# Gate and up projections of the FFN by seven products over all 1024 tokens of a core

## What was changed

Gate and up now follow the pattern of the recurrence's projections. The first two feature blocks are done directly (8 groups of 16 matmuls). The other 62 gate blocks and 62 up blocks are 62 quartets, gate and up of a pair of blocks in turn, of seven products of 8 matmuls over all 1024 tokens. VectorE forms the five sums of the tokens once, and for each quartet the five sums of weights and four of results; ScalarE copies two partial results of each quartet and does Silu of the gate quartets. The weights of gate and up are loaded and freed of the zero point once. The hidden features of token half 0 stay in `hh[0]`; those of half 1 go by 1 KB a partition through `hs` to DRAM (`hidden1`) and come back as `hh[1]` in 8 transfers, as soon as the down projection of half 0 can start; the normalised tokens of half 1 go the same way. The down projection takes its weights in single blocks from 5 buffers.

```diff
+BANK = (1, 3, 5, 0, 2, 4)
+FIRST = tuple((b, s, h) for h in range(2) for b in range(2) for s in range(2))
+G_FIRST = NTT * 4
+N_GROUPS = G_FIRST + len(FIRST)
+NFQ = KI - 2
...
+            for ic in range(KI):
+                sy.wait_ge(s_vo, vo_h1(ic))
+                sy.dma_start(out=d_hh[ic], in_=hs[ic % 4][:]).then_inc(s_sp[ic % 4], 16)
+            sy.wait_ge(s_vo, VO_DN)
             sy.dma_start(out=bc[:], in_=d_dsc.broadcast_to([128, D])).then_inc(s_bc, 16)
+            sy.wait_ge(s_mm, MM_DN)
...
+            for c in range(8):
+                sy.dma_start(out=hh[1][:, 8 * c:8 * c + 8, :],
+                             in_=d_hh[8 * c:8 * c + 8].rearrange("k p n -> p k n")).then_inc(s_hr, 16)
...
+            for r in range(NFQ):
+                w1, w2 = 4 + 2 * r, 5 + 2 * r
+                f_bank_free(r, "C11", r % 2)
+                t.wait_ge(s_of, w1 + 1)
+                t.wait_ge(s_xc, 52)
+                product(r % 2, lambda k: wb[fslot(w1)][:, k, :], xl[S2], True)
+                if r >= 1:
+                    f_finish_q(r - 1)
+                f_bank_free(r, "C22", 2 + r % 2)
+                t.wait_ge(s_of, w2 + 1)
+                product(2 + r % 2, lambda k: wb[fslot(w2)][:, 8 + k, :], xl[S3], True)
+                if r >= 1:
+                    f_finish_p(r - 1)
+                t.wait_ge(s_cb, CB_FFN + 5 * r + 1)
+                t.wait_ge(s_cp, CP_FFN + 2 * r + 1)
+                product(r % 2, lambda k: fc[r % 2][0][:, k, :], xl[B22], False)
+                t.wait_ge(s_cb, CB_FFN + 5 * r + 2)
+                t.wait_ge(s_cp, CP_FFN + 2 * r + 2)
+                product(2 + r % 2, lambda k: fc[r % 2][1][:, k, :], xl[B11], False)
+                f_bank_free(r, "G", 4 + r % 2)
+                t.wait_ge(s_cb, CB_FFN + 5 * r + 3)
+                product(4 + r % 2, lambda k: fc[r % 2][2][:, k, :], xl[S1], True)
...
             for tc in range(2):
-                tiles_in(4 * (tc + 1))
-                off = tc * FFN_BLOCKS
-                for ic in range(KI):
-                    for s in range(2):
-                        t.wait_ge(s_of, off + 2 * ic + s + 1)
-                        g = g_gu(tc, ic, s)
-                        w = w_gu(tc, ic, s)
-                        group_free(g)
-                        for k in range(16):
-                            ins = t.matmul(psA[:, bank(g), :], wf[w % NF][:, k, :], xln[tc][k // 8][:, k % 8, :],
-                                           start=(k == 0), stop=(k == 15))
-                        ins.then_inc(s_mm, 1)
...
+                if tc == 1:
+                    t.wait_ge(s_hr, 16 * 8)
                 for dg in range(4):
...
+                    last = 4 if tc == 1 and dg == 3 else 0
+                    for b in range(16 - last):
+                        t.wait_ge(s_of, 2 * KI + tc * 64 + dg * 16 + b + 1)
+                        if b == 15:
+                            t.wait_ge(s_vo, VO_DN)
                         for j in range(4):
-                            part(j, p)
+                            down(tc, dg, b, j)
...
+            for r in range(NFQ):
+                if r >= 1:
+                    f_g(r - 1)
+                f_wsum(r, 2)
+                if r >= 1:
+                    f_c11(r - 1)
+                    f_piece(r - 1, "C11")
+                f_wsum(r, 3)
+                f_wsum(r, 4)
+                f_e(r)
+                if r >= 1:
+                    f_c22(r - 1)
+                    f_piece(r - 1, "C22")
+                if r + 1 < NFQ:
+                    take_off(6 + 2 * r)
+                    take_off(7 + 2 * r)
+                    f_wsum(r + 1, 0)
+                f_piece(r, "C12")
+                if r + 1 < NFQ:
+                    f_wsum(r + 1, 1)
+                else:
+                    take_down(0)
+                f_piece(r, "C21")
...
             v.wait_ge(s_bc, 32)
+            for j in range(4):
+                v.wait_ge(s_sp[j], KI * 4)
             for tc in range(2):
...
+                    for b in range(16):
+                        take_down(tc * 64 + dg * 16 + b + 3)
```

More of the change, by code:

```diff
@@ L21 @@
 NB = 6
-NF = 6
+NDN = 5
 PF, PZG, PZ, PGA, PGB = range(5)
@@ L55, in by_scalar, with mm_at, cs_at, cs @@
     return q_kind(q) in (PF, PZG, PGA)
-def mm(q, name):
[L61 to L67, removed]
-MM_OUT = ND + 7 * NQ
[L75 to L80, removed]
+def mm_at(base, n, q, name):
+    if name in ("N7", "N6"):
+        if q == n - 1:
+            return base + 5 + 7 * q + (1 if name == "N7" else 2)
+        return base + 5 + 7 * q + (2 if name == "N7" else 4)
+    if q == 0:
+        return base + 1 + ("M3", "M4", "M5", "M2", "M1").index(name)
+    return base + 5 + 7 * (q - 1) + {"M3": 1, "M4": 3, "M5": 5, "M2": 6, "M1": 7}[name]
+def cs_at(base, n, q, name):
+    if name == "E":
+        return base + 1 + (4 * q - 1 if q else 0)
+    if q == n - 1:
+        return base + 1 + 4 * q + {"G": 1, "C11": 2, "C22": 3}[name]
+    return base + 1 + 4 * q + {"G": 1, "C11": 2, "C22": 4}[name]
+def mm(q, name):
+    return mm_at(ND, NQ, q, name)
+def cs(q, name):
+    return cs_at(0, NQ, q, name)
+MM_OUT = ND + 7 * NQ
 AO, VO = [], []
@@ L103, in d_vo, with first_count, fm, fs @@
     return sum(DIRECT[i][2] == PZ for i in range(g + 1))
-FFN_GROUPS = 2 * KI + 16
-G_FFN = NTT * 4
-N_GROUPS = G_FFN + 2 * FFN_GROUPS
+BANK = (1, 3, 5, 0, 2, 4)
[3 more added lines that the diff above has]
+NFQ = KI - 2
+MM_FFN = MM_OUT + N_GROUPS
+MM_DN = MM_FFN + 7 * NFQ
+CS_FFN = 4 * NQ
+CB_FFN = 5 * NQ
+CP_FFN = 2 * NQ
+AO_FFN = AO_END + 4
+VO_FFN = VO_END + G_FIRST + 4
+VO_DN = VO_FFN + 2 * NFQ
+BANK_DN = (0, 2, 4, 1, 3, 5)
 def g_out(tt, dc):
     return tt * 4 + dc
[L117 to L152, removed]
+def first_count(d):
+    return d // 2 + 1
+def fm(r, name):
+    return mm_at(MM_FFN, NFQ, r, name)
+def fs(r, name):
+    return cs_at(CS_FFN, NFQ, r, name)
+def ao_f(r):
+    return AO_FFN + 4 * (r // 2)
+def vo_f(r):
+    return VO_FFN + 4 * (r // 2)
+def dn(tc, dg, j):
+    return tc * 16 + dg * 4 + j
+def vo_h1(ic):
+    if ic < 2:
+        return VO_END + G_FIRST + 3 + ic
+    return vo_f(ic // 2 * 2 - 1) + (1 if ic % 2 == 0 else 4)
 def vs(n, i):
@@ L220, in build_program @@
     bc = at("bc", [128, D], F32, 196)
-    gas = [at(f"gas{j}", [128, 512], F32, 176 + 2 * j) for j in range(3)]
-    wf = wb + [at(f"wf{j}", [128, 16, 128], BF16, 186 + 4 * j) for j in range(2)]
-    wd = [b[:].rearrange("p a c -> p (a c)") for b in wf]
+    wd = [b[:].rearrange("p a c -> p (a c)") for b in wb + [at("wd4", [128, 16, 128], BF16, 192)]]
     M = 204
@@ L245, in build_program @@
     s_w = [sem(f"s_w{j}") for j in range(4)]
-    s_wf = [sem(f"s_wf{j}") for j in range(NF)]
+    s_wd = [sem(f"s_wd{j}") for j in range(NDN)]
     s_wo = sem("s_wo")
@@ L250, in build_program @@
     s_st = sem("s_st")
+    s_sp = [sem(f"s_sp{j}") for j in range(4)]
+    s_xl = sem("s_xl")
+    s_hr = sem("s_hr")
+    s_xr = [sem(f"s_xr{j}") for j in range(4)]
     s_mm = sem("s_mm")
     s_ss = sem("s_ss")
-    s_pair = sem("s_pair")
+    s_rd = sem("s_rd")
     s_tr = sem("s_tr")
@@ L391, in _ @@
                 g.dma_start(out=wo_k(k), in_=d_wo[k]).then_inc(s_wo2, 16)
-            for tc in range(2):
-                for ic in range(KI):
-                    for s in range(2):
[L395 to L398, removed]
+            g.wait_ge(s_cb, 5 * NQ)
+            g.wait_ge(s_mm, mm(NQ - 1, "M4"))
+            for w, (b, s, h) in enumerate(FIRST[:4]):
+                g.dma_start(out=wb[fslot(w)][:], in_=d_gu[b, s]).then_inc(s_w[fslot(w)], 16)
+            for r in range(NFQ):
+                for b in range(2):
+                    w = 4 + 2 * r + b
+                    if r < 2:
+                        g.wait_ge(s_mm, MM_OUT + G_FIRST + 4 + 2 * r + b + 1)
+                    elif b == 0:
+                        g.wait_ge(s_mm, fm(r - 2, "M4"))
+                        g.wait_ge(s_cb, CB_FFN + 5 * (r - 1))
+                    g.dma_start(out=wb[fslot(w)][:], in_=d_gu[2 + r // 2 * 2 + b, r % 2]).then_inc(s_w[fslot(w)], 16)
+            for n in range(128):
+                tc, dg, b = n // 64, n // 16 % 4, n % 16
+                if n in (0, 2):
+                    r = NFQ - 2 + n // 2
+                    g.wait_ge(s_cb, CB_FFN + 5 * (r + 1))
+                    g.wait_ge(s_mm, fm(r, "M4"))
+                elif n == 4:
+                    g.wait_ge(s_mm, fm(NFQ - 1, "M3"))
+                elif n >= NDN:
+                    p = n - NDN
+                    if p % 16 == 15:
+                        g.wait_ge(s_mm, MM_DN + dn(p // 64, p // 16 % 4, 3) + 1)
+                    else:
+                        g.wait_ge(s_rd, p // 16 * 15 + p % 16 + 1)
+                dst = wd[n % NDN]
+                g.dma_start(out=dst, in_=d_dn[dg, b].rearrange("p a c -> p (a c)")).then_inc(s_wd[n % NDN], 16)
         @block.tensor
@@ new lines, in _ @@
+            tiles_in(4)
+            for d, (b, s, h) in enumerate(FIRST):
```

(243 more changed lines are left out.)

124 lines of the change are left out of this document (54 added, 70 removed).

## What the kernel has to compute

```python
xn = rmsnorm(x, rms_w)                                   # D = S = 2048
gate = silu(xn @ Wga.T) * (xn @ Wgb.T)
f = sigmoid(xn @ Wf.T + bf)
z = (xn @ Wz.T) * sigmoid(xn @ Wzg.T)
h = scan(h = f * h + z)                                  # over the sequence
x = layernorm(x + (gate * h) @ Wout.T + bout + x)
# FFN, I = 8192, 8-bit weights with zero point 128
g = x @ ((gate_w - 128) * gate_scale[:, None]).T
u = x @ ((up_w - 128) * up_scale[:, None]).T
y = (silu(g) * u) @ ((down_w - 128) * down_scale[:, None]).T
x = layernorm(x + y)
```

## Baseline

| | before |
|---|---|
| median of 3 runs | 2306.06 us (2304.66 to 2717.9) |
| the profiled execution's time | 2305.57 us |
| span of its slowest core | 2304.0 us |
| TensorE (PE) busy | 2245.5 us, 97% |
| VectorE (DVE) busy | 1087.2 us, 47% |
| ScalarE (ACT) busy | 363.9 us, 16% |
| GpSimd (POOL), which issues the weight loads, busy | 313.5 us, 14% |
| HBM read, written | 279.04 MB, 8.39 MB |
| mean granted TensorE clock, by core | 0.993 to 0.996 |

### Profiler output for the unedited kernel

How to read it: one execution, slowest core, us unless ns; L and a number is a source line. 1 busy time by engine, 2 the same in 40 slices (tenths; PEclk the granted TensorE clock), 3 DMA queues, 4 the chain that set the end, 5 groups by cost and what they waited for, 6 DMA issues and landing times.

```text
span 2304.0 us, 29483 instructions; the slowest of 8 cores (2301.2 to 2304.0 us)
## 1 busy us (share of the span) xinstructions
PE 2245.5 (97%) x10680; PEld 1025.8 (45%) x10680; DVE 1087.2 (47%) x1641; ACT 363.9 (16%) x519; POOL 313.5 (14%) x534
## 2 busy tenths in 40 slices
PE   4999999999999989999999999999999999999997
PEld 2444444444444434444444444444444444444443
DVE  4577887666666657623333322333433333332333
ACT  3324222222222210100100100000220010010001
POOL 0000000011011100011111211111112121111110
PEclk9999999999999999999999999999999999999999
DMA  9556454666656652344444444444554444444444
GB/s 255 95 112 127 83 90 85 109 101 103 108 100 103 103 135 74 110 155 148 155 154 149 154 154 139 156 155 147 193 192 154 155 148 154 155 146 147 149 161 146
DMA packets 85243, 314.50 MB, mean 137 GB/s; under 512 B 10096, under 2 KB 10096, under 8 KB 83824
## 3 DMA queue, kind: packets, MB, share of 16 engines
q0 software_dynamic: 76032, 276.86, 46.1%
q1 hardware_dynamic: 9072, 35.77, 4.6%
HBM read 279.04 MB, written 8.39 MB: 125 GB/s over the span
## 4 chain that ended last, share of the span: by engine, by line
PE 94%; DVE 2%; DMA 1%; issue 1%; SPq 1%; ACT 0%; DVEq 0%; ACTq 0%
PE psA L587 38%; PE psA L453 31%; PE psA L601 19%; PE psA L556 5%; PE psA L437 1%; DMA xs<-x_pre_fm 1%; SPq L308 1%; DVE xq L764 0%; PE psB L539 0%; DVE hj L789 0%; DVE xq L770 0%; PE psB L421 0%; PE psB L410 0%; DVE tB L849 0%; SPq L312 0%
## 5 line engine op out<-in xcount | busy, mean ns | idle before, releaser
L453 PE MATMUL psA<-xq,wc 128*128 128x512 bf16 x2440 | 548.0, 379 | 4.4 <-ACT tB L676 2.2
L453 PEld LDWEIGHTS psA<-xq,wc 128*128 128x128 bf16 x2440 | 238.5, 98 | 293.7 <-issue 7.3
L972 DVE TENSOR_SCALAR wb<-wb 128x2048 bf16<-128x2048 bf16 x256 | 178.1, 698 | 396.5 <-DMA wb<-wgu 205.9
L601 PE MATMUL psA<-wb,hh 128*128 128x512 bf16 x1344 | 294.1, 379 | 2.6 <-DVE hh L1010 2.6
L732 ACT ACTIVATE gas<-psA,gscv 128x512 f32<-128x512 f32 x128 | 88.0, 688 | 964.5 <-PE psA L587 964.4
L453 PE MATMUL psA<-xq,wb 128*128 128x512 bf16 x976 | 230.8, 379 | 0.0
L1010 DVE SCALAR_TENSOR_TENSOR hh<-psA,uscv,gas 128x512 bf16<-128x512 f32 x128 | 96.0, 750 | 272.8 <-PE psA L587 259.7
L601 PEld LDWEIGHTS psA<-wb,hh 128*128 128x128 bf16 x1344 | 131.4, 98 | 161.6 <-issue 3.5
L972 DVE TENSOR_SCALAR wf<-wf 128x2048 bf16<-128x2048 bf16 x128 | 88.9, 698 | 207.9 <-DMA wf<-wgu 107.8
L387 POOL DMA_DIRECT2D wb<-wgu x172 | 111.7, 650 | 459.5 <-PE psA L587 443.8
L587 PE MATMUL psA<-xln_c,wb 128*128 128x512 bf16 x688 | 162.5, 379 | 0.0
(11 more groups left out here) (95 smaller groups left out, 1865.3 us busy)
## 6 DMA issues: line engine op xcount, KB each, us to landing
wb<-wgu POOLq DMA_DIRECT2D x172, 512.0 KB, 3.6
wf<-wgu POOLq DMA_DIRECT2D x84, 512.0 KB, 3.6
wb<-wdn POOLq DMA_DIRECT2D x84, 512.0 KB, 3.9
wf<-wdn POOLq DMA_DIRECT2D x44, 512.0 KB, 3.9
wb<-wf POOLq DMA_DIRECT2D x32, 512.0 KB, 8.1
wb<-wzg POOLq DMA_DIRECT2D x32, 512.0 KB, 7.7
wb<-wz POOLq DMA_DIRECT2D x32, 512.0 KB, 8.2
xs<-x_pre_fm SPq DMA_DIRECT2D x16, 512.0 KB, 14.5
```

The costliest lines, as they stand in the source:

```text
L453: ins = t.matmul(psA[:, bank, :], w(k), x[:, k, :], start=(first and k == 0), stop=(k == 7), skip_group_check=True)
L601: ins = t.matmul(psA[:, bank(g), :], hh[:, k, j * 128:(j + 1) * 128], wd[w % NF][:, (i % 4) * 512:(i % 4 + 1) * 512], start=(k == 0), stop ...
L972: v.tensor_scalar(wf[w % NF][:], wf[w % NF][:], -128.0, None, ALU.add).then_inc(s_of, 1)
```

## Timing with the edit

New time over old: 0.9551, so faster.

The changed kernel takes 2201.94 us (median of 4 runs, 2201.32 to 2624.1) against 2305.73 us before (median of 4, with one more execution than the page before): a ratio of 0.9551, 95% interval 0.9532 to 0.9569. That is 103.8 us or 4.5% less; the forecast was 2205 us.

A forecast was written before the change was run, and what follows sets the result against it. The prediction took TensorE to bound the kernel where the change acts, in gate and up. From 2306 us it took 106 us for 496 matmuls and added 5 us on the path: 2205 us, range 2195 to 2226.

The forecast's parts named there:

- TensorE bounds gate and up: Gate and up matmuls: TensorE always busy at full clock from 900 to 1310 us, so only fewer matmuls help.
- 496 matmuls at 0.214 us are 106 us: Gate and up: 62 quartets go from 64 to 56 matmuls, removing 106 us, all on the path.
- Halved weight traffic is worth nothing: Gate and up weight loads: halving their traffic removes no wait, since none is there.
- VectorE's added work fits: Gate/up quartets: VectorE needs 7.6 and 10.6 us, 9.1 on average, against TensorE's 12.0, without a lasting wait.
- the strongest other end: Up quartets' 10.6 us don't fit VectorE's order; TensorE waits 1.5 us per quartet, giving back 93 us; within 2%: 0.05.
- 2 to 4 us for the token sums and the turn from direct groups to quartets: Start of gate and up: an estimated 2 to 4 us added on the path.
- 2 to 5 us at the start of the down projection: Added on the path: VectorE waits for down scales and last stores before weights, beside the 8 MB coming back.
- Single blocks stay hidden: Down projection: single-block steps, 3.4 us of TensorE against 0.7 us of VectorE, cost no time.
- its 5 us on the path: Token sums with turn to quartets, and down projection start: 5 us added in the forecast's sum.

## Review

### Why the prediction was right

The forecast was 2205 us with 2195 to 2226; measured were 2201.9. The main cause of the outcome is the number of matmuls in a stage where TensorE is never idle: 62 quartets of 56 matmuls in place of 64, 496 fewer. With the eight matmuls of each quartet put back as a repeated product, and all else of the change left in, the kernel took 2308.13 us in an execution with all cores at full clock, and 0.998 (0.9928 to 1.0032) of the time before; its cores at full clock (0.99 or more) took 2304.5 us on average, those of the kernel before on the same chip 2302.9 us. So all the rest of the change together costs 1.6 us. Point by point:

- TensorE bounds gate and up, before and after: right. It is busy for 600.00 of 600 us in the changed stage at the full granted clock, 1.00.
- 496 matmuls at 0.214 us are 106 us: right within 1 us. In the changed kernel's stage 2781 matmuls fill 600 us, 0.2157 us each, which makes 107.0; putting them back cost 106.2 us by the one execution at full clock and 107.4 us by the cores at full clock. By the Trainium skill ("TensorE: Matmul & The Clock Gate", section "Wait — 56ns, not 53.3ns?") back-to-back matmuls of 512 columns start 215.7 ns apart at 2.4 GHz; the trace agrees with its 0.2157 us at a granted clock of 1.00.
- Halved weight traffic is worth nothing: right. With 120 of the 128 gate and up loads issued twice, 184 GB/s in place of 99 in the stage, the ratio to the kernel before was 0.9547, against 0.9551 without.
- VectorE's added work fits: right, with more room than forecast. The forecast put 9.1 us in a quartet of 12.0, 76% busy; the trace shows 8.42 of 12.08, 70%. The term was mis-sized because it added mean durations of 0.68 to 0.75 us, while VectorE starts independent operations of that length 0.60 to 0.67 us apart. Extra passes of 0.69 us each added 0.57 us. With two passes more over each weight block, 10.7 us of work in a quartet, the time did not change (0.9543 of the time before, against 0.9551); with four passes more, 13.0 us, it rose by 96 us to 2298.23 us. That this is the time which the forecast named as the strongest other end (2298 us) is chance: it took 55% more VectorE work than the change brings.
- That the up quartets, with their four products more, might not fit by themselves was the wrong form of that rival. In the run with two passes more VectorE was taken up for 12.7 us in each up quartet by its work and the gaps of its own order, and for 10.1 us in each gate quartet; TensorE, at 12.08 us for either, did not wait. What counts is the average over a gate and an up quartet, gaps included.
- 2 to 4 us for the token sums and the turn from direct groups to quartets: over-sized. TensorE waited 1.3 us there. Another 2.6 us on the slowest core came from a place that the forecast didn't name, the end of the output projection, where two stores of normalised tokens run beside the last residual load. With the stores and the first four zero-point passes moved back, the wait was gone on all eight cores, but the cores at full clock gained only 0.6 us on average and the slowest 2 us (2199.93 us), which the intervals don't separate from nothing.
- 2 to 5 us at the start of the down projection: over-sized. On core 7 VectorE does wait there 7.2 us for the down scales, which land in 6.5 us, but three blocks freed of their zero point stand ready, 10.4 us of TensorE's work, so TensorE goes on without a gap, though with only 0.1 us to spare (the fourth block is free of its zero point at 1752.51 us, TensorE is done with the third at 1752.63). Only on cores 1 and 4, where VectorE waits 7.9 and 8.0 us, does TensorE wait, 0.8 and 0.9 us. The 8 MB that come back raise the DMA traffic to 371 GB/s for a while and delay no block that TensorE needs. Single blocks stay hidden, as forecast, but for the end: there every core loses 1.2 to 1.8 us, where the last four blocks are taken together and only five buffers exist. This cause is read from the chain of waits; no run changed it.

The sum on the slowest core, 7: 107.0 us less for matmuls; two waits of 1.3 us for the hidden features between gate/up and the down projection gone; new waits of 2.6 us (end of the output projection), 1.3 us (turn to quartets), 1.5 us (last down blocks) and 0.1 us (first layer norm). That makes 104.1 us; the core went from 2303.5 to 2200.0 us, 103.5 us. The mechanism of the forecast holds, but that its total came within 3 us is in part luck: its 5 us on the path stand against 5.5 us of new waits, of which only 1.3 us lie where it put them, and it had no term for the 2.6 us that went.

The timeline of VectorE in the changed kernel shows why its work was over-sized: operations of 0.68 to 0.75 us start 0.60 to 0.67 us apart, and only one that needs the result of the operation before it starts 0.17 us after that one's end:

```profile
1300.69 0.69 DVE L1154 TENSOR_TENSOR fc<-wb 128x1024 bf16<-128x1024 bf16 x1 [0.17 <-DVE wb L1119]
1301.30 0.75 DVE L1136 SCALAR_TENSOR_TENSOR hs<-psA,uscv,fg 128x512 bf16<-128x512 f32 x1
1301.96 0.68 DVE L1154 TENSOR_TENSOR fc<-wb 128x1024 bf16<-128x1024 bf16 x1
1302.56 0.74 DVE L1136 SCALAR_TENSOR_TENSOR hh<-psA,uscv,fg 128x512 bf16<-128x512 f32 x1
```

The start of the down projection on core 7 in the timeline of VectorE, where the wait of 7.16 us costs TensorE nothing (just), and the chain of waits over it, which stays on TensorE but for 0.03 us:

```profile
1743.97 0.69 DVE L1125 TENSOR_SCALAR wb<-wb 128x2048 bf16<-128x2048 bf16 x1
1751.82 0.69 DVE L1125 TENSOR_SCALAR wb<-wb 128x2048 bf16<-128x2048 bf16 x1 [7.16 <-DMA bc<-down_sc]
```
```profile
1699.97 42.30 PE psA L505 x196
1742.27 10.36 PE psA L708 x48
1752.63 0.03 issue
1752.66 7.50 PE psA L708 x34
```

### What to carry to other kernels

Where TensorE has no idle time in a stage, the gain of a change is the matmuls it saves times their spacing (0.216 us here), and traffic or VectorE passes that it saves besides are worth nothing; where it adds VectorE work, compare the average over the period of the pattern, and use the spacing of operations and the gaps in their order, not the sum of mean durations. Then look for new waits at the seams of stages: a store issued right behind a load that the next layer norm needs, or a last group of blocks that takes nearly all buffers, cost up to 3 us each on the slowest core here. A wait of VectorE at such a seam costs only what exceeds the work that already stands ready for TensorE.

### What the runs showed of the hardware that was not expected

- VectorE's independent operations overlap: 0.69 us long, they start 0.60 us apart (0.66 us behind one of 0.75 us), and each extra pass took 0.57 us more of the stage (from 8.42 to 10.7 and 13.0 us a quartet with 4 and 8 passes more).
- Two stores of 512 KB issued 0.8 and 1.3 us behind a load of 1 MB on the same queue lengthened the load from 4.9 to 5.2 us to 6.4 to 8.4 us, on all eight cores. Whether another queue would have helped was not tried.
- Seven products with VectorE 89% busy ran at TensorE's full pace (600.00 of 600 us); at 96% busy (573.78 us), the rest being almost all gaps of its own order, VectorE was the limit.
